# Sorting a graph layer's messages in groups of 256 edges with 3-slot blocks, and passing the sort's one-hots from layer 1 to layer 2 through DRAM

## What was changed

Groups have 2 tiles (256 edges) and blocks 3 slots: there are 4 sorts in a step, each into 104 blocks by 6 products with one-hots 128 x 312, so 24 products in place of 40. Four smaller scatters take the place of two. The one-hots are double-buffered by step. In layer 1 VectorE makes them and a DMA stores those of a step (128 x 2496 elements of 2 bytes) to DRAM; in layer 2 a DMA loads them and VectorE makes none. The order of TensorE's and ScalarE's work in a step is rearranged for 4 sorts. The preparation works on 1612 groups in place of 806; the count reads 49 rows of 3 slots per bucket and partition in place of 30 rows of 5, in two buffers in place of three.

```diff
-SLOTS = 5
-GROUPS = ALL_TILES // PAIRS
-CHUNKS, CH_GROUPS = 13, 62
+SLOTS = 3
+BLOCKS = 104
+SORT_TILES = 2
+SORTS = TILES // SORT_TILES
+GROUPS = ALL_TILES // SORT_TILES
+CHUNKS, CH_GROUPS = 13, 124
+HALVES, HALF_GROUPS = 2 * CHUNKS, CH_GROUPS // 2
-PER_CHUNK, CHUNKS_IN = 5, 6
-BATCH = 5
+SORTED = 128
+HOTS = TILES * SLOTS * BLOCKS
+PER_CHUNK, CHUNKS_IN = 7, 7
+BATCH = 7
...
# preparation: rows of the mail table
-                for c in range(CHUNKS):
+                for c in range(HALVES):
                     dve.wait_ge(tiles_in[c % 2], 32 * (c // 2 + 1))
                     nc.vector.scalar_tensor_tensor(out=moved_tile[c % 2], in0=start_tile[c % 2], scalar=part,
                                                    in1=step_tile[c % 2], op0=ALU.is_le, op1=ALU.mult
                                                    ).then_inc(dest_part, 1)
...
# SyncE
+                def store_hots(s):
+                    after(sp, hot_ready, SORTS * (s.n + 1))
+                    sp.sem_inc(gate, 1)
+                    sp.dma_start(dram["hots"][bass.ds(s.n, 1), :, :].rearrange("o p k -> p (o k)"),
+                                 hot_rows[:, s.odd, :]).then_inc(hot_moved[s.odd], 16)
+                def load_hots(s):
+                    after(sp, sorted_done, SORTS * (s.n - 1))
+                    sp.sem_inc(gate, 1)
+                    sp.dma_start(hot_rows[:, s.odd, :],
+                                 dram["hots"][bass.ds(s.n, 1), :, :].rearrange("o p k -> p (o k)")
+                                 ).then_inc(hot_moved[s.odd], 16)
                     def body(s):
+                        if not first and s.has_prev and s.prev().has_prev:
+                            load_hots(s)
                         if s.later(2):
                             load_attributes(s.later(2))
                         if s.later(3):
                             load_window(s.later(3))
+                        if first and s.has_prev:
+                            store_hots(s.prev())
...
# GpSimd
                     nc.gpsimd.indirect_dma_start(
-                        mail[:, :], bass.IndirectOffsetOnAxis(dest_idx[:, 2 * s.odd + c:2 * s.odd + c + 1], 0),
-                        box[:, 2 * s.odd + c, :], None).then_inc(mailed[2 * s.odd + c], 16)
+                        mail[:, :], bass.IndirectOffsetOnAxis(dest_idx[0:BLOCKS, s.odd, c:c + 1], 0),
+                        box[0:BLOCKS, SORTS * s.odd + c, :], None).then_inc(mailed[SORTS * s.odd + c], 16)
...
# TensorE
                     def sort_messages(s, c):
-                        after(pe, hot_ready, 2 * s.n + c + 1)
+                        if first:
+                            after(pe, hot_ready, SORTS * s.n + c + 1)
+                        else:
+                            after(pe, hot_moved[s.odd], (s.half + 1) * 16)
                         after(pe, message_low, s.n + 1)
                         after(pe, numbers_set, s.n + 1)
-                        after(pe, boxed, 2 * s.n + c)
+                        after(pe, boxed, SORTS * s.n + c)
                         pe.sem_inc(gate, 1)
                         for k in range(SLOTS):
-                            for t in range(PAIRS):
-                                mm = nc.tensor.matmul(sort_ps[:, k * SORTED:(k + 1) * SORTED],
-                                                      one_hot[:, c, t, k * P:(k + 1) * P],
-                                                      upper[:, s.odd, c * PAIRS + t, M0:M0 + SORTED],
-                                                      start=(t == 0), stop=(t == PAIRS - 1))
+                            for t in range(SORT_TILES):
+                                mm = nc.tensor.matmul(sort_ps[0:BLOCKS, k * SORTED:(k + 1) * SORTED],
+                                                      one_hot[:, s.odd, c, t, k * BLOCKS:(k + 1) * BLOCKS],
+                                                      upper[:, s.odd, c * SORT_TILES + t, M0:M0 + SORTED],
+                                                      start=(t == 0), stop=(t == SORT_TILES - 1))
                     def body(s):
-                        edge_product(s, 0)
-                        edge_product(s, 1)
-                        if s.has_prev and s.prev().has_prev:
-                            sort_messages(s.prev().prev(), 1)
+                        for j, c in enumerate(late):
+                            edge_product(s, j)
+                            if s.has_prev and s.prev().has_prev:
+                                sort_messages(s.prev().prev(), c)
                         if s.has_next:
                             key_product(s.next())
                         edge_product(s, 2)
+                        edge_product(s, 3)
+                        if s.has_prev:
+                            sort_messages(s.prev(), 0)
                         if s.has_next:
                             hidden_product(s.next())
-                        edge_product(s, 3)
                         if s.later(2):
                             pick_slots(s.later(2))
                         if s.has_prev:
-                            sort_messages(s.prev(), 0)
+                            sort_messages(s.prev(), 1)
...
# VectorE
                     def positions(s, c):
-                        after(dve, sorted_done, 2 * s.n + c - 1)
-                        for t in range(PAIRS):
-                            ins = nc.vector.tensor_scalar(one_hot[:, c, t, :], ramp[:],
-                                                          s.cols(pos, c * PAIRS + t, 1), None, ALU.is_equal)
+                        after(dve, sorted_done, SORTS * (s.n - 2) + c + 1)
+                        after(dve, hot_moved[s.odd], s.half * 16)
+                        for t in range(SORT_TILES):
+                            ins = nc.vector.tensor_scalar(one_hot[:, s.odd, c, t, :], ramp[:, 0:SLOTS * BLOCKS],
+                                                          s.cols(pos, c * SORT_TILES + t, 1), None, ALU.is_equal)
                         ins.then_inc(hot_ready, 1)
                     def body(s):
...
                             message_low_part(s.prev())
-                            positions(s.prev(), 0)
+                            if first:
+                                for c in early:
+                                    positions(s.prev(), c)
                         join_keys(s, 0)
...
-                        if s.has_prev:
-                            positions(s.prev(), 1)
+                        if first and s.has_prev:
+                            for c in late:
+                                positions(s.prev(), c)
```

More of the change, by code:

```diff
@@ L88 @@
 IN_BUCKET = N // BUCKETS
-SLOTS = 5
-GROUPS = ALL_TILES // PAIRS
-CHUNKS, CH_GROUPS = 13, 62
[L92 to L95, removed]
+SLOTS = 3
[4 more added lines that the diff above has]
+CHUNKS, CH_GROUPS = 13, 124
+CH_TILES = CH_GROUPS * SORT_TILES
+HALVES, HALF_GROUPS = 2 * CHUNKS, CH_GROUPS // 2
+SPLIT = 8 * HALF_GROUPS
+PIECES = tuple((lo, min(lo + 18, CH_GROUPS)) for lo in range(0, CH_GROUPS, 18))
+RANKS = len(PIECES) * SORT_TILES
+ROOM, LEAST = 6272, 5760
 TAIL = ROOM - LEAST
@@ L98 @@
 RC1, RC2 = 3 * F1 + 4, 3 * F2 + 2
-SORTED = 100
-PER_CHUNK, CHUNKS_IN = 5, 6
-BATCH = 5
+SORTED = 128
+HOTS = TILES * SLOTS * BLOCKS
+SPANS = tuple((lo, min(lo + SPLIT, GROUPS)) for lo in range(0, GROUPS, SPLIT))
+PER_CHUNK, CHUNKS_IN = 7, 7
+BATCH = 7
 BATCHES = PER_CHUNK * SLOTS // BATCH
@@ L354, in order_edges @@
         blocks = sb("blocks", [BUCKETS, GROUPS])
-        running = [sb(f"running{k}", [BUCKETS, GROUPS]) for k in range(2)]
+        scanned = keep["target"][:].bitcast(F32).rearrange("p (k g) -> p k g", k=2)
+        running = [scanned[0:BUCKETS, k, :] for k in range(2)]
         begin = sb("begin", [BUCKETS, GROUPS])
@@ L506, in _ @@
                 then(nc.vector.memset(only_last[:, BUCKETS:BUCKETS + 1], 1.0))
-                for r in range(4):
-                    then(nc.vector.memset(trash[:, r::4], float(BUCKETS * ROOM + P * r)))
+                for r in range(2 * SORTS):
+                    then(nc.vector.memset(trash[:, r::2 * SORTS], float(BUCKETS * ROOM + P * r)))
                 then(nc.vector.tensor_scalar(room_at[:], by_part[rows, 3:4], float(ROOM), None, ALU.mult))
@@ L555, in _ @@
                 dve.wait_ge(folded, 2)
-                then(nc.vector.tensor_copy(running[0][:], blocks[:]))
+                then(nc.vector.tensor_copy(running[0], blocks[:]))
                 k, w = 0, 1
@@ L586, in _ @@
                     for n, (lo, hi) in enumerate(PIECES):
-                        for t in range(4):
-                            m = 16 * c + 4 * n + t
+                        for t in range(SORT_TILES):
+                            m = RANKS * c + SORT_TILES * n + t
                             w = hi - lo
@@ L865, in edge_layer @@
         hot_ready = sem("hot_ready")
+        hot_moved = two("hot_moved")
         sorted_done = sem("sorted_done")
         boxed = sem("boxed")
```

(49 more changed lines are left out.)

152 lines of the change are left out of this document (79 added, 73 removed).

## The computation

```python
def _forward(node_attr, edge_attr, edge_vec, ..., edge_index):
    src, dst = (edge_index[0], edge_index[1])
    w = _edge_weights(edge_attr, fc0_w1, fc0_b1, fc0_w2, fc0_b2)   # relu(edge_attr @ w1 + b1) @ w2 + b2
    x = node_attr[dst]
    msg_s = jnp.einsum('ei,eij->ej', x, wa) * inv
    msg_v = jnp.einsum('ei,eij,ec->ejc', x, wb, sh1) * inv
    msg = jnp.concatenate([msg_s, msg_v.reshape(E, NV * 3)], axis=-1)
    out = _seg_mean(msg, src, N)
    s0 = _bn_scalar(out[:, :NS], bn0_gs, bn0_bs)
    ...
    s, v = s0[dst], v0[dst]
    msg = (path_a + path_b) * float(1.0 / np.sqrt(NS + NV))
    node1 = _seg_mean(msg, src, N)
    return _bn_scalar(node1, bn1_gs, bn1_bs)
```

## Baseline

| | |
|---|---|
| time, median of 3 runs | 8646.84 us (8643.07 to 8651.16) |
| profiled execution: time, span | 8643.6 us, 8641.8 us |
| VectorE (DVE) busy | 8001.4 us, 93% |
| TensorE (PE) busy | 6887.1 us, 80% |
| weight loads of TensorE (PEld) busy | 4345.3 us, 50% |
| ScalarE (ACT) busy | 2084.1 us, 24% |
| GpSimd (POOL) busy | 1838.1 us, 21% |
| moved by DMA | 637.83 MB, mean 74 GB/s |

### One profiled run, no edit

The page is one execution under the profiler, slowest core; times in us unless marked ns, Lnnn a source line. Parts: engine busy times, 40 slices in busy tenths (PEclk is TensorE's granted clock), DMA queues, the critical chain, the costliest instruction groups (busy, mean ns, idle before and its releaser), DMA issues. The chain is left out here.

```text
span 8641.8 us, 309506 instructions
## 1 busy us (share of the span) xinstructions
PE 6887.1 (80%) x97278; PEld 4345.3 (50%) x97278; DVE 8001.4 (93%) x25314; ACT 2084.1 (24%) x6204; POOL 1838.1 (21%) x2436
## 2 busy tenths in 40 slices
PE   1783888888888887888866888888888888888887
PEld 1212666666666664333325666666666666433332
DVE  7798999999999998999987999999999999999998
ACT  0001444444444442000002333333333333100000
POOL 0001333333333331000002333333333333200000
PEclk9999999999999999999988999999999999999999
DMA  4003222222222222222213333333333333211111
GB/s 160 2 1 132 72 72 72 72 72 72 72 72 72 72 72 75 74 76 76 74 58 91 89 88 89 88 89 88 89 88 89 89 89 89 64 44 42 43 43 41
DMA packets 517541, 637.83 MB, mean 74 GB/s; under 512 B 299502, under 2 KB 302925, under 8 KB 516330
## 3 DMA queue, kind: packets, MB, share of 16 engines
q1 hardware_dynamic: 452141, 492.47, 23.0%
q0 software_dynamic: 64480, 142.48, 5.0%
q10 hardware_dynamic: 720, 0.92, 0.0%
HBM read 465.02 MB, written 170.04 MB: 73 GB/s over the span
## 5 line engine op out<-in xcount | busy, mean ns | idle before, releaser
L1057 POOL DMA_INDIRECT mail<-arena,dest_idx x1612 | 1659.1, 1029 | 3671.1 <-ACT arena L1175 3602.9
L1360 PE MATMUL sort_ps<-parts,arena 128*128 128x100 bf16 x32240 | 1724.0, 207 | 858.5 <-DVE arena L1637 855.0
L1678 DVE TENSOR_SCALAR arena<-ramp,number 128x500 bf16<-128x500 f16 x7500 | 2028.3, 345 | 142.1 <-PE weight_ps L1390 46.5
L1390 PE MATMUL weight_ps<-arena 128*85 128x500 bf16 (+1 forms) x7500 | 1851.3, 379 | 377.5 <-DVE arena L1678 337.7
L1360 PEld LDWEIGHTS sort_ps<-parts,arena 128*128 128x128 bf16 x32240 | 1536.3, 96 | 1008.1 <-issue 1007.7
L1637 DVE TENSOR_SCALAR arena<-ramp,pos 128x640 bf16<-128x640 f16 x6448 | 2043.1, 379 | 0.0
L1609 DVE TENSOR_TENSOR arena<-weight_ps,factor 128x240 f32<-128x240 f32 (+1 forms) x3224 | 1373.8, 441 | 184.6 <-PE weight_ps L1348 170.0
L1390 PEld LDWEIGHTS weight_ps<-arena 128*85 128x85 bf16 (+1 forms) x7500 | 731.2, 112 | 1475.9 <-issue 1026.2
L1348 PE MATMUL weight_ps<-arena,hidden 64*128 64x120 f32 (+1 forms) x12896 | 1453.9, 323 | 1.3 <-issue 1.3
L1348 PEld LDWEIGHTS weight_ps<-arena,hidden 64*128 64x128 f32 x12896 | 937.6, 186 | 742.1 <-issue 657.0
L1617 DVE TENSOR_REDUCE parts<-arena 128x80 f32<-128x480 f32 (+1 forms) x1612 | 1180.1, 732 | 27.8
(11 more groups left out here) (216 smaller groups left out, 3756.5 us busy)
## 6 DMA issues: line engine op xcount, KB each, us to landing
attr<-in_attr SPq DMA_DIRECT2D x1612, 96.0 KB
place_row<-place_rows SPq DMA_DIRECT2D x403, 256.0 KB, 3.3
arena<-mail SPq DMA_DIRECT2D x150, 550.0 KB, 3.6
arena<-mail SPq DMA_DIRECT2D x150, 312.5 KB, 2.9
mail<-arena,dest_idx POOLq DMA_INDIRECT x1612, 2.9
window<-node SPq DMA_DIRECT2D x403, 33.0 KB, 1.8
slot_row<-slot_rows SPq DMA_DIRECT2D x806, 12.0 KB, 2.5
mail<-zero SPq DMA_DIRECT2D x25, 440.0 KB
```

Of the source, the lines that this page charges most:

```text
L1057: nc.gpsimd.indirect_dma_start(mail[:, :], bass.IndirectOffsetOnAxis(dest_idx[:, 2 * s.odd + c:2 * s.odd + c + 1], 0), box[:, 2 * s.odd + ...
L1360: mm = nc.tensor.matmul(sort_ps[:, k * SORTED:(k + 1) * SORTED], one_hot[:, c, t, k * P:(k + 1) * P], upper[:, s.odd, c * PAIRS + t, M0:M0 ...
L1390: mm = nc.tensor.matmul(tally_ps[0:PARTS, odd, 0:IN_BUCKET], mail_in[:, k % 3, i * BATCH + j, 0:PARTS], spread_hot[:, m % 2, j, :], start= ...
L1678: ins = nc.vector.tensor_scalar(spread_hot[:, m % 2, j, :], ramp[:, 0:IN_BUCKET], number[:, k % 2, i * BATCH + j:i * BATCH + j + 1], None, ...
```

## A guess before measuring

VectorE was taken to bound both step stages (94% and 96% busy), with layer 2 becoming bound by TensorE. 8647 - 430 - 580 - 40 + 90 gave about 7690 us; predicted 7680, range 7400 to 8000.

## Timing with the edit

Change in run time: +2.5%.

The changed kernel takes 8865.74 us (median of 4 runs, 8822.06 to 8894.79) beside 8646.11 us before on the same chip: a ratio of 1.0249, 95% interval 1.020 to 1.030. It is slower, by 2 to 3%. The profiled execution took 8894.8 us, its span is 8892.7 us.

What follows compares the result with a forecast made beforehand.

Steps and rivals of the forecast that it cites:

- price of nothing for late loads: Both layers' steps: the sum 8647 - 430 - 580 - 40 + 90 has no term for loads that come late.
- window loads may come late: Remark on DMA: stored and loaded one-hots, 639 KB a step, raise it to about 200 GB/s, window loads may come late.
- strongest way to the other side: Scatters and 639 KB transfers make windows and one-hots late, 2.5 us a step in each layer, near 8800 us; slower 0.05.
- the rate of the transfers (about 200 GB/s): DMA traffic, from 72 and 87 GB/s to about 200 with the one-hots stored and loaded.
- Layer 1's steps from 6.41 to 5.3 us, a saving of 430 us: Layer 1: VectorE's step falls from 5.96 to about 4.8 us, TensorE's is 4.8; with waits 5.3, saving about 430 us.
- TensorE's sort was to fall from 2.1 us a step to 1.6: Sort on TensorE: 40 products cost 2.14 us a step; the 24 should cost 1.3 to 2.0, taken as 1.6.
- Narrower weights, the reason given for allowing 2.0 us: Sort products on TensorE: weights, no longer 128 columns, may load less well, so 1.3 to 2.0 us.
- The one-hots were scaled by columns: Layer 1's sort one-hots on VectorE: from 317 ns each to about half, an estimate of 165 ns by columns.
- Layer 2's steps from 7.1 to 5.7 us, a saving of 580 us: Layer 2: one-hots vanish, VectorE 6.87 to 4.3 us, TensorE bounds at 5.3; with waits 5.7, saving about 580 us.
- The preparation, 90 us more: Preparation for twice the groups: 13 more rounds, 65 us, and scans of double length, in all about 90 us.
- The counts, 40 us less: Count stages of both layers: 2% fewer one-hots, about 40 us less.

## Afterwards

### Why the prediction was wrong

**The main cause of the slower time is where the change puts the load of the one-hots in SyncE's program: ahead of layer 2's attribute, window and placement loads, which then go out too late.** With that load moved behind them, and nothing else, the kernel took 8261.8 us in place of 8865.7, and layer 2's steps 2501 us in place of 3192. The load overwrites one-hots that the sorts of two steps earlier use, so SyncE holds it until they are done, and with it every load behind it: SyncE stood there 440.8 us of 1000 in layer 2, and 2.3 us with the load moved. The kernel before issued the placement rows (256 KB a step, of which VectorE makes a one-hot matrix) 8.3 us ahead of their use. In the steps in which VectorE now waits for them they went out 2.6 us before it came to them, and took 4.4 us to land (medians). VectorE waits up to 4.1 us, the last part of the messages stands behind that wait in its program, the sort waits for the messages, and TensorE, having stood, runs on at 1.2 GHz for a while.

The 624 KB on the way ahead of the placement rows are not what made them late. With the load moved, they landed no sooner, 4.8 us after their issue in place of 3.9 (medians of the recorded landings; 3.3 before), and nothing waited, as they went out 6.1 us ahead of their use. The Trainium skill (DMA: Bandwidth & Descriptors, Queues, rings and completion order) says that each DMA engine takes the descriptors of a ring in order, and that SyncE's loads share one row of rings. That order may lengthen the landing; it does not explain the wait here, since the longer landings made none.

Of the 1.71 us that the move is worth in a step, 0.78 is TensorE's idle time (0.93 a step, 305 us in 328 steps, against 0.15, 57 us in 370) and 0.93 its busy time (6.99 against 6.06 us) at a clock of 0.84 in place of 0.99. That the standing lowers the clock is read from the step shown and from the clock's return; it was not tested by itself.

The step of the prediction that failed here is its price of nothing for late loads. It named them in a remark (window loads may come late) and as its strongest way to the other side, and gave "slower" a chance of 0.05. It looked at the rate of the transfers (about 200 GB/s) and not at what SyncE waits for ahead of each; the rate was no limit, since with the new order the same data passed at 206 GB/s without the wait. That the other way was put near 8800 us is luck: 2.5 us more in each of 2 x 403 steps are 2015 us, which on top of 7690 make about 9700, and layer 1's loads were not late at all.

**Layer 1's steps from 6.41 to 5.3 us, a saving of 430 us: 8 us.** The prediction took VectorE to fall from 5.96 to 4.8 us of work a step and TensorE from 5.3 to 4.8. The mechanism was half right: VectorE's share fell from 94% to 87%, and TensorE's wait of about 1 us a step for one-hots vanished. Three terms were mis-sized or missing.

- TensorE's sort was to fall from 2.1 us a step to 1.6. It stayed at 2.18. The price of 53 ns a product had been read from runs of 20 products, which take 1.06 us; a run of 6 takes 0.52 to 0.55 us, 87 to 92 ns each, since every run ends with the full duration of its last product (219 ns). The products also move 128 columns in place of 100, which stood in the diff and was overlooked: with 100 columns and the same weights a run of 6 took 0.46 us at 2.4 GHz, so four of them 1.84 us a step. Narrower weights, the reason given for allowing 2.0 us, were not it: with 128 weight columns in two slots of three, loads took a median of 97 ns in place of 125, but a run still 0.50 to 0.52 us.
- The one-hots were scaled by columns, 317 ns for 640 to 165 for 312. They took 252 ns of busy time each, and VectorE's step is about 5.5 us and not 4.8. An instruction has a part that doesn't shrink. The count's one-hots of 500 columns (2028.3 us for 7500, 270 ns) showed it before: with the 317 ns of 640, a line through both gives 207 ns for 312. Within a run the new ones do start 210 ns apart (median); the rest up to 252 is the end of each run of four, after every second of which VectorE now stands and waits. The Trainium skill (VectorE: DVE Perf Modes, The TRN2 errata) says that operations reading SBUF pay a fixed extra time each; the sign agrees, and the size is the measured one.
- TensorE got new waits: 0.56 us a step for the relu, as the change puts the hidden product (from which the relu makes the next step's input) late, and 0.25 us for the sort's one PSUM buffer, emptied four times a step. They are not simply the order's fault: with the hidden product early again the relu wait went, the wait for that buffer rose to 0.91 us, and a step took 6.8 us while the clock was at 2.4 GHz.

So one limit replaced another of the same height: 5.51 us of TensorE's work (86.3% of a step of 6.39 us) and 0.88 us of its idle time, where 6.0 us of VectorE's work (93.6% of 6.41 us) had set the step. What layer 1 would take with the sort at its forecast price no run shows.

**Layer 2's steps from 7.1 to 5.7 us, a saving of 580 us.** TensorE did become the bound, as forecast; with the late loads mended by the new order a step takes 6.21 us. TensorE's work in it is 6.06 us where 5.3 was forecast, and 0.5 us of the difference is again the sort (343.4 us in 162 steps, 2.12 us, not 1.6). With the new order layer 2's steps save 390 us (2891 - 2501); in the order of the change the late loads turned this into a loss of 301.

**The preparation, 90 us more: right** (91.5 us). The 13 more rounds, forecast at 65 us, took 65.5 (VectorE's two rows 81.6 and 49.4 us in place of 40.8 and 24.7); the other 26 were not taken apart.

**The counts, 40 us less: 135 us less.** The one-hots, 7350 in place of 7500, fell from 2028 to 1970 us of VectorE's time, 58 where 40 was forecast, and its idle time ahead of them also halved:

```profile
L1678 DVE TENSOR_SCALAR arena<-ramp,number 128x500 bf16<-128x500 f16 x7500 | 2028.3, 345 | 142.1 <-PE weight_ps L1390 46.5
```

```profile
L1736 DVE TENSOR_SCALAR arena<-ramp,number 128x500 bf16<-128x500 f16 x7350 | 1970.4, 347 | 72.2 <-PE weight_ps L1443 19.4
```

The first row is the kernel before, the second after; 58 and 70 us make 128 of the 135, which are the counts with the node stage. That batches of 7 in place of 5, with fewer handovers, account for the idle time is likely, and was not tested.

**The two halves of the change.** The smaller groups alone, with each layer making its own one-hots, took 8765 us, 1.4% slower than before. The passing of one-hots through DRAM costs another 100 us in the order of the change and gains 503 us with its loads last (8765 - 8262).

### What to carry to other kernels

A load that has to wait for late work before it may start belongs behind the loads that another engine needs next, since a wait in the issuing engine's program holds back all that stands behind it: look at what each load waits for, and how long before its use it goes out, before looking at GB/s. Price an instruction that gets smaller by a line through two rows of different size, and a group of products that gets shorter by the length of a whole run with its end, never by columns or by the mean of a long run. When an engine's work shrinks, write down the next engine's order of waits, because there a shared buffer or a late producer takes over.

### What the runs showed of the hardware that had not been expected

TensorE's granted clock fell in two kernels that gave it shorter runs of products or another order of them; why it did is not shown. Moving 100 columns in place of 128 in 24 products a step made each run of products shorter (0.46 us, not 0.55) and every execution of the kernel longer, with a lower mean clock (0.75 to 0.83, beside 0.89 to 0.90 in the changed kernel). With the hidden product early, the clock stood at 2.4 GHz until about 1570 us and then fell while TensorE worked on. Windows of 10 us of that kernel (PEclk is the granted clock, 0.50 is 1.2 GHz):

```profile
core 0: us, PE busy (x) PEld busy (x) DVE busy (x) ACT busy (x) POOL busy (x), PEclk, DMA share, GB/s
1560.00:1570.00 10.00, 7.71 (x110) 5.39 (x109) 7.93 (x28) 4.55 (x13) 6.09 (x8) 1.00 0.45 127
...
1590.00:1600.00 10.00, 9.34 (x87) 6.28 (x89) 5.61 (x20) 2.93 (x8) 4.33 (x6) 0.50 0.37 112
```

TensorE was busy 77% of the first window and 93% of the second, and yet the clock came back to 2.4 GHz only now and then: from 1700 to 2600 us its mean is 0.55, with TensorE busy 92%. The Trainium skill (TensorE: Matmul & The Clock Gate, Part 1: The HAM clock gate) names the two rates, an idle one of 1.2 GHz and a busy one of 2.4. Here a stage stayed near the lower one although TensorE was idle for only 8% of it.

A scatter cost GpSimd as much with fewer rows: 1041 ns with 104 in layer 1 and 1008 in layer 2, where 128 rows had taken 1022 and 1037. So four in a step in place of two doubled GpSimd's time, from 35% to 69% of layer 1's stretch.
